# Two heads on 64 partitions each: score matmuls side by side and a ring of three PSUM banks

### What is the reference?

```python
x = x + attn(layernorm(x))           # per core x is 512 x 128; 16 heads of 8 channels
x = x + ffn(layernorm(x))
# attn
q, k, v = proj(x, wq, bq), proj(x, wk, bk), proj(x, wv, bv)
scores = einsum('bhqd,bhkd->bhqk', q, k) / sqrt(8)
bias = rel_bias[relative_position_bucket(key - query)]      # 32 buckets, constant outside a band
attn = softmax(scores + bias)
out = einsum('blc,dc->bld', einsum('bhqk,bhkd->bhqd', attn, v), wo) + bo
# ffn
r = sigmoid(xr @ W_r.T); k = square(relu(xk @ W_k.T)); out = r * (k @ W_v.T)
```

### What does the change do?

- Head a of a pair now has its rows on partitions 64a to 64a+58: 2 shift rows, 9 rows of far-bias constants, 48 score rows. Both passes contract over 59 partitions of one side instead of 96 and 116. The query stack has one slot per pair, not per head, and needs no zeroed rows.
- The constants take part in the maximum pass too. The bias table of a head keeps only its band of 256 columns, with a zone of zeros before it; the fills of `bias_tab` from `near_bias` (2 by ScalarE, 6 by GpSimd) are gone. The constant rows of the key stack are made on VectorE ahead of the loop, not by 8 ScalarE operations in it.
- The band of the second pass has its three parts in two slots of 64 partitions per head, so it takes 8 matmuls per head and unit instead of 4. Matmuls of the two sides stand next to each other in the order of TensorE.
- Maximum tiles and shift transposes take turns in a ring of three PSUM banks, in place of two banks and `ps_misc`.
- The second pass is nine ticks behind, not six; the warming matmuls inside the loop are gone; `band_parts` is made in other steps; the loads of stacks, band and constants are regrouped.

```diff
+SIDE = 64
-MAX_ROWS = 2 * QK_ROWS
-CONST_ROW = SHIFT_ROW + SHIFTS
-EXP_ROWS = CONST_ROW + 2 * CONSTS
+CTRL = SHIFTS + CONSTS
+ROWS = CTRL + QK_ROWS
-ACT_FILLS = 2
+DVE_ZONES = 9
+BAND_SLOTS = 2
-SHIFT_LAG, LOADED_LAG, EXP_LAG = 2, 3, 6
+SHIFT_LAG, LOADED_LAG, EXP_LAG = 3, 3, 9
-FIRST_EXPS = (11, 13, 15, 17, 20, 22, 24, 27)
+FIRST_EXPS = (13, 15, 17, 19)
+MAX_BANKS = 3
-SELECT_TICK, V_TICK, PROJ_BIAS_TICK = 2, 6, 10
+SELECT_TICK, V_TICK, PROJ_BIAS_TICK = 2, 6, 14
...
+        turns = []
+        for t in range(TICKS):
+            if t < MAX_TICKS:
+                turns.append(("max", t))
+            if shift_pair_at(t) is not None:
+                turns.append(("shift", shift_pair_at(t)))
+
+        def turn_bank(kind, n):
+
+            return ps_max[:, turns.index((kind, n)) % MAX_BANKS, :]
...
             def max_scores(n):
...
-                if n >= 2:
-
-                    pe.wait_ge(maxed, n - 1)
+                wait_turn("max", n)
+                side = slice(SIDE * a, SIDE * a + ROWS)
                 for c in range(CHUNKS):
                     first = qb * P + c * CHUNK
-                    mm = pe.matmul(ps_max[n % 2][c * CHUNK:(c + 1) * CHUNK, :],
-                                   q_stack[0:MAX_ROWS, 2 * p + a, first:first + CHUNK], k_stack[0:MAX_ROWS, p, :],
-                                   start=True, stop=True)
+                    mm = pe.matmul(turn_bank("max", n)[c * CHUNK:(c + 1) * CHUNK, :],
+                                   q_stack[side, p, first:first + CHUNK], k_stack[side, p, :], start=True, stop=True)
...
             for t in range(TICKS):
+                starting, scored = exp_unit_at(t), exp_unit_at(t - 1)
                 if t < MAX_TICKS:
                     max_scores(t)
+                if starting is not None:
+                    exp_scores(starting, 0)
+                    exp_band(starting, 0, 0)
+                    exp_scores(starting, 1)
+                elif scored is not None:
+                    exp_band(scored, 1, 0)
+                    exp_band(scored, 0, 1)
+                    exp_band(scored, 1, 1).then_inc(exp_scored, 1)
...
-                if 1 <= t < FIRST_EXPS[0] and t not in SELECT_TICKS and t not in V_TICKS:
-                    keep_warm_chunks(spare_bank)
...
@@ ScalarE, in the loop
-                if t % TILES == 0 and t < MAX_TICKS:
-                    p = t // TILES
-                    nc.scalar.activation(k_stack[MAX_ROWS:EXP_ROWS, p, :], bits(slice(MAX_ROWS, EXP_ROWS), BC_KEYS, LEN),
-                                         ACT.Copy, scale=k_scale[MAX_ROWS:EXP_ROWS, p:p + 1]).then_inc(k_const_ready, 1)
...
@@ VectorE, after the first layer norm
+            dve.wait_ge(const_copied, 1)
+            dve.wait_ge(fc_loaded, 16)
+            const = k_const
+            for less in range(PARTS - 1):
+                chain(nc.vector.tensor_copy(k_const_part[:, :], const[:, :]))
+                chain(nc.vector.scalar_tensor_tensor(k_const_less[less][:, :], k_const_part[:, :],
+                                                     fc_sb[:, FC_MASK + less:FC_MASK + less + 1], const[:, :],
+                                                     ALU.mult, ALU.add))
+                const = k_const_less[less]
+            chain(nc.vector.tensor_copy(k_const_part[:, :], const[:, :]))
+            nc.vector.tensor_scalar(k_scale[:, :], k_const_part[:, :], fc_sb[:, FC_MASK + 2:FC_MASK + 3], None,
+                                    ALU.add).then_inc(k_scale_ready, 1)
+            dve.wait_ge(k_scale_ready, 1)
+            dve.wait_ge(bc_loaded, 16)
+            for p in range(FIRST_PAIRS):
+                nc.vector.tensor_scalar(k_diag[:, p, :], bits(slice(0, P), BC_IDENT, P), k_scale[:, p:p + 1], None,
+                                        ALU.mult).then_inc(k_diag_ready, 1)
+            for p in range(FIRST_PAIRS, PAIRS):
+                nc.vector.tensor_scalar(k_stack[:, p, :], bits(slice(0, P), BC_KEYS, LEN), k_scale[:, p:p + 1], None,
+                                        ALU.mult).then_inc(k_ctrl_ready, 1)
```

More of the change, by code:

```diff
@@ L173, in bit_constants @@
     bits = np.zeros((P, BC_COLS), np.uint16)
-    for r in range(PARTS * CHUNK):
+    for r in range(P):
         bits[r, BC_CHUNK + r % CHUNK] = BF16_ONE
@@ L436, in load_tab, with load_band @@
             def load_tab(p):
-                sp.dma_start(bias_tab[:, 2 * p:2 * p + 2, TAB_BAND:TAB_ZERO], bass.AP(
+                sp.dma_start(bass.AP(bias_tab, 2 * p * TAB_END + TAB_BAND,
+                                     [[TABS, P], [TAB_END, 2], [1, TAB_END - TAB_BAND]]), bass.AP(
                     bias_line_dram.tensor, 2 * p * LINE + TAB_BAND - BAND_AT,
[L439 to L445, removed]
+                    [[1, P], [LINE, 2], [1, TAB_END - TAB_BAND]])).then_inc(tab_loaded[p], 16)
+            def load_band(slot, first, end, loaded):
+                parts_of = range(BAND_SLOTS * slot, min(BAND_SLOTS * (slot + 1), PARTS))
+                for part in parts_of:
+                    for a in range(2):
+                        row = SIDE * a + CHUNK * (part % BAND_SLOTS)
+                        sp.dma_start(band_tab[row:row + CHUNK, slot, first:end, :], bass.AP(
+                            band_line_dram.tensor, (part * HEADS + 2 * first + a) * BAND_LINE,
+                            [[1, CHUNK], [2 * BAND_LINE, end - first], [1, BAND]])
+                            ).then_inc(loaded[slot], 16)
             def write_image(part, t, first, end, written):
@@ L467, in load_shift @@
                 sp.wait_ge(shift_copied, p - FIRST_LOADED + 1)
-                sp.dma_start(q_stack[SHIFT_ROW:SHIFT_ROW + SHIFTS, 2 * p:2 * p + 2, :],
-                             shift_rows[p % 2][:, :]).then_inc(shift_loaded[p % 2], 16)
+                for a in range(2):
+                    sp.dma_start(q_stack[SIDE * a:SIDE * a + SHIFTS, p, :],
+                                 shift_rows[p % 2][a * SHIFTS * NB:(a + 1) * SHIFTS * NB, :]
+                                 ).then_inc(shift_loaded[p % 2], 16)
             def pack_output(g):
@@ L482, in _ @@
             sp.dma_start(sel_bits[0:FIRST_CHANNELS, :], select_bits).then_inc(sel_loaded, 16)
+            for a in range(2):
+                sp.dma_start(q_stack[SIDE * a:SIDE * a + CTRL, FIRST_PAIRS:, :].bitcast(U16), bass.AP(
+                    qconst.tensor, 0, [[LEN, CTRL], [0, PAIRS - FIRST_PAIRS], [1, LEN]])).then_inc(q_const_loaded, 16)
             sp.wait_ge(line_ready, 2)
@@ L515, in _ @@
                     write_image(part, t, NEXT_CHANNELS, P, image_written)
-            load_band(GH, HEADS)
+            for slot in range(BAND_SLOTS):
+                load_band(slot, FIRST_PAIRS, PAIRS, late_band_loaded)
             sp.dma_start(wo_packed[:, :, :], wo_rows).then_inc(wo_loaded, 16)
@@ L544, in keep_warm, with select_k @@
                               start=True, stop=True)
-            def keep_warm_chunks(bank):
+            def select_k(p, part, bank):
                 for c in range(CHUNKS):
[L548 to L554, removed]
-                return mm
@@ L557, in select_q @@
-            def select_q(p, a, part, bank, cols):
-                for c in range(MAX_ROWS // CHUNK):
-                    mm = pe.matmul(bank[c * CHUNK:(c + 1) * CHUNK, cols],
-                                   selection(SEL_Q + ((part * FIRST_PAIRS + p) * 2 + a) * MAX_ROWS, c),
-                                   parts[:, 0, part, cols], start=part == 0, stop=part == PARTS - 1)
-                return mm
+                    mm = pe.matmul(bank[c * CHUNK:(c + 1) * CHUNK, :], selection(SEL_K + (part * FIRST_PAIRS + p) * P, c),
+                                   parts[:, 1, part, :], start=part == 0, stop=part == PARTS - 1 and c % 2 == 1)
@@ new lines, in select_k, with select_q, k_control @@
+                return mm
+            def select_q(p, part, bank, cols):
+                for c in range(CHUNKS):
+                    mm = pe.matmul(bank[c * CHUNK:(c + 1) * CHUNK, cols], selection(SEL_Q + (part * FIRST_PAIRS + p) * P, c),
+                                   parts[:, 0, part, cols], start=part == 0, stop=part == PARTS - 1 and c % 2 == 1)
+                return mm
+            def k_control(p, bank):
+                pe.wait_ge(k_diag_ready, p + 1)
+                for a in range(2):
+                    mm = pe.matmul(bank[SIDE * a:SIDE * a + CHUNK, :], k_diag[:, p, SIDE * a:SIDE * a + CHUNK],
+                                   bits(slice(0, P), BC_KEYS, LEN), start=False, stop=True)
+                return mm
@@ new lines, in q_control, with wait_turn @@
+            def q_control(bank, cols):
+                for a in range(2):
+                    mm = pe.matmul(bank[SIDE * a:SIDE * a + CHUNK, cols], bits(slice(0, P), BC_IDENT + SIDE * a, CHUNK),
+                                   bits(slice(0, P), BC_QUERIES + cols.start, cols.stop - cols.start),
+                                   start=False, stop=True)
+                return mm
```

(96 more changed lines are left out.)

346 lines of the change are left out of this document (140 added, 206 removed).

### Where does the old version spend its time?

One profiled execution on the slowest core, in us unless ns is written; L12 is line 12 of the kernel. 1 busy time (PEld: TensorE's weight loads), 2 busy tenths in 40 slices (PEclk: granted clock), 3 DMA queues, 4 the chain that ended last, 5 costly groups with the idle time before them and its releaser, 6 DMA issues.

```text
span 91.4 us, 3015 instructions; the slowest of 8 cores (89.8 to 91.4 us)
## 1 busy us (share of the span) xinstructions
PE 83.2 (91%) x1224; PEld 47.9 (52%) x1224; DVE 69.7 (76%) x212; ACT 59.1 (65%) x92; POOL 28.6 (31%) x60
## 2 busy tenths in 40 slices
PE   5989899999999899999998999998999999999900
PEld 2233644445635334487534676444684798647800
DVE  4488098998599998989999989999656309884640
ACT  0476492466859998479895598976769940098500
POOL 7998968991071010045013110105100500000000
PEclk9999999999999999999999999999999999999999
DMA  2950855883699879540351460100100000000011
GB/s 52 188 116 10 79 153 121 56 171 78 51 157 318 164 166 227 91 81 22 89 46 27 91 45 8 25 11 5 25 11 0 7 0 0 0 0 0 7 57 61
DMA packets 8957, 6.44 MB, mean 70 GB/s; under 512 B 2829, under 2 KB 8846, under 8 KB 8942
## 3 DMA queue, kind: packets, MB, share of 16 engines
q1 hardware_dynamic: 8606, 6.03, 36.0%
q10 hardware_dynamic: 336, 0.20, 0.7%
HBM read 4.60 MB, written 1.48 MB: 67 GB/s over the span
## 4 chain that ended last, share of the span: by engine, by line
PE 58%; DVE 26%; DMA 4%; ACT 3%; issue 3%; POOL 0%; DVEq 0%; SPq 0%
DVE ps_max L1043 16%; PE ps_max L582 11%; PE ps_out L670 9%; PE ps_exp L635 8%; DMA rb_sb<-rel_bias 4%; PE ps_exp L642 3%; PE ps_max L543 3%; PE ps_exp L559 3%; ACT probs L849 2%; PE ps_max L809 2%; DVE maxes L1043 2%; PE ps_misc L670 2%; PE ps_out L762 2%; PE ps_max L679 2%; PE ps_exp L553 2%
## 5 line engine op out<-in xcount | busy, mean ns | idle before, releaser
L1043 DVE CUSTOM_DVE_ANT_0 ps_max<-ps_max,bias_tab 128x512 f32<-128x512 f32 x64 | 42.8, 712 | 3.3 <-PE ps_max L582 2.2
L849 ACT ACTIVATE probs<-ps_exp 128x1024 f32<-128x1024 f32 x32 | 32.5, 1024 | 9.5 <-PE ps_exp L642 9.2
L582 PE MATMUL ps_max<-k_stack,q_stack 96*32 96x512 bf16 x256 | 27.4, 384 | 1.3 <-DVE maxes L1043 1.0
L635 PE MATMUL ps_exp<-q_stack,k_stack 116*32 116x512 bf16 x256 | 26.7, 381 | 0.3 <-ACT probs L849 0.3
L642 PE MATMUL ps_exp<-band_tab,bc_bits 96*32 96x128 bf16 (+4 forms) x256 | 19.5, 240 | 0.0
L670 PE MATMUL ps_out<-probs,v_sb 128*32 128x256 f32 (+1 forms) x200 | 18.5, 404 | 0.0
L582 PEld LDWEIGHTS ps_max<-k_stack,q_stack 96*32 96x32 bf16 x256 | 7.7, 93 | 13.8 <-DVE maxes L1043 8.8
L642 PEld LDWEIGHTS ps_exp<-band_tab,bc_bits 96*32 96x32 bf16 x256 | 9.5, 97 | 3.4
L635 PEld LDWEIGHTS ps_exp<-q_stack,k_stack 116*32 116x32 bf16 x256 | 9.3, 95 | 3.5 <-ACT probs L849 1.3
L1244 POOL CAST shift_parts<-maxes 128x8 bf16<-128x8 f32 x8 | 1.5, 189 | 26.7 <-issue 16.1
L1043 DVE DVE_READ_ACCUMULATOR2_ANT maxes<- 128x1 f32 x64 | 9.0, 141 | 0.0
(11 more groups left out here) (143 smaller groups left out, 114.3 us busy)
## 6 DMA issues: line engine op xcount, KB each, us to landing
bias_tab<-bias_line_dram SPq DMA_DIRECT2D x8, 128.0 KB, 5.2
k_stack<-k_image SPq DMA_DIRECT2D x6, 96.0 KB, 3.2
q_stack<-q_image SPq DMA_DIRECT2D x12, 48.0 KB, 2.0
band_tab<-band_line_dram SPq DMA_DIRECT2D x3, 180.0 KB, 5.0
q_stack<-qconst SPq DMA_DIRECT2D x2, 144.0 KB
w_sb<-weights SPq DMA_DIRECT2D x2, 128.0 KB, 3.3
y<-y_sb SPq DMA_DIRECT2D x2, 128.0 KB, 2.2
k_image<-parts SPq DMA_DIRECT2D x1, 192.0 KB, 5.0
```

What stands on the lines that cost most here:

```text
L582: mm = pe.matmul(ps_max[n % 2][c * CHUNK:(c + 1) * CHUNK, :], q_stack[0:MAX_ROWS, 2 * p + a, first:first + CHUNK], k_stack[0:MAX_ROWS, p, ...
L635: pe.matmul(ps_exp[e % 2][c * CHUNK:(c + 1) * CHUNK, a, :], k_stack[0:EXP_ROWS, p, first:first + CHUNK], q_stack[0:EXP_ROWS, 2 * p + a, :] ...
L849: nc.scalar.activation(probs[g % 2][:, p % 2, :, kb, :], ps_exp[e % 2][:, :, :], ACT.Exp).then_inc(exped, 1)
L1043: nc.vector.tensor_tensor_reduce(ps_max[n % 2][:, :], ps_max[n % 2][:, :], window, 1.0, -3.0e38, ALU.add, ALU.max, maxes[p % 2][:, a, qb:q ...
```

### How fast was the old version?

| | |
|---|---|
| time, median of 3 runs | 93.82 us (93.36 to 94.23) |
| span of the profiled execution | 91.4 us on its slowest core (89.8 to 91.4) |
| PE busy | 83.2 us (91%), 1224 matmuls |
| VectorE (DVE) busy | 69.7 us (76%) |
| ScalarE (ACT) busy | 59.1 us (65%) |
| GpSimd (POOL) busy | 28.6 us (31%) |
| granted TensorE clock | 1.00 in nearly the whole span |

### Did it help?

Change in run time: +11.4%.

| | before | after |
|---|---|---|
| time, median of 5 runs | 93.82 us (93.12 to 94.23) | 104.25 us (104.19 to 104.32) |
| ratio after to before | | 1.114 (95% interval 1.106 to 1.123) |
| span of the profiled execution, slowest core | 91.4 us | 102.4 us |
| span, other cores | 89.8 to 91.2 us | 93.9 to 102.0 us |
| mean granted TensorE clock of the cores | 0.99 to 1.00 | 0.83 to 0.96 |

The kernel became slower by 10.4 us; 92.7 us, faster by 1 us, was forecast. In each of the five executions after, one or two cores, not always the same, have a span of 101.6 to 102.5 us at a mean clock of 0.83 to 0.85, and the others 93 to 98 us at 0.91 to 0.98. The slowest sets the time.

What follows compares the result with a forecast made beforehand. VectorE was taken to bound the ticks where the change acts. The terms summed as 93.8 - 2.2 + 0.5 + 0.4 + 0.2 = 92.7 us, range 90.8 to 94.8.

Steps and rivals of the forecast that it cites:

- the main term of the sum: VectorE's idle time before the maximum tiles: about 2.2 of 3.3 us won back if TensorE drops well under VectorE.
- The worst case that it named: Matmuls of the two sides don't overlap, and the start has its full delay of 2 us: about 95.5 us.
- the full 2 us in the start: Start delay before the projection's results are used, taken as 2 us in the slow case instead of 0.5 us.
- the terms of 0.4 and 0.2 us: Loaded pairs wanted up to 1.5 us earlier cost 0.4 us; the longer lag at the end costs 0.2 us.
- the band's 0.1 us per unit: Second pass: without overlap of the sides, the doubled band matmuls cost TensorE some 0.1 us per unit.
- VectorE bounds the ticks, and the sides overlap so that TensorE gets under it: Two ticks: TensorE about 1.4 us against VectorE's 1.3 to 1.5; if sides overlap, TensorE drops well under VectorE.
- 2.2 us back in the maximum tiles: The 64 maximum tiles: about 2.2 of 3.3 us idle time back, not more, as VectorE's tiles stay as long.
- three rounds of sums and their spreading: VectorE work counted within the 64 maximum tiles: some 1.6 us each, raising 42 us to nearly 47.
- Start 0.5 us later: VectorE's added start work, estimated at 2.6 to 5 us, goes into a hole of 2.81 us: 0.5 us delay.
- Loaded pairs come too late by 0.4 us: Loaded pairs are wanted up to 1.5 us earlier while the transfers stay as many: 0.4 us.
- End 0.2 us longer: After the last maximum, one more exponential of 1.02 us, partly hidden in the last shifts' pause: 0.2 us.

### Why was the prediction wrong?

**Main cause.** TensorE's granted clock falls to 0.50 (1.2 GHz) twice, in holes that the change makes on TensorE, and VectorE, which makes the maximum tiles, then waits for score matmuls: its idle time ahead of these tiles rose from 3.3 to 12.2 us. The slowest core ran at 0.50 from 14.0 to 41.3 us and again from 44.7 to 51.6 us, and took 102.4 us against 91.4. With both holes filled with idle matmuls (zeros into a bank that isn't in use; ten in the start and a group of four in each of five ticks) and nothing else changed, the clock of the profiled execution stayed at 0.99 to 1.00 on every core, that of the others at 0.96 or more, and the time was 96.77 us (1.036 of before) instead of 104.25 us (1.114). The difference of the ratios, 0.078 of 93.3 us, is 7.3 us, some 70% of the loss. With the start alone filled it was 97.98 us. With the ticks alone filled it was 104.85 us, and there the one execution in four in which no core kept the first fall for long took 98.47 us. So the first fall is the one that counts for the slowest core. The remaining 3.4 us are left with both holes filled.

The step that failed is the main term of the sum, 2.2 us of VectorE's idle time won back because TensorE gets ahead. It rests on matmuls that cost in the change what they cost before: the clock of 1.00 in the rows of before was taken as given, and a fall of it was put at nothing without a reason. On the slowest core this idle time grew by 8.9 us. The prediction never asked what TensorE would do with the time that it saves and with the time that VectorE's new work makes it wait. The worst case that it named was that matmuls of the two sides don't overlap, at 95.5 us; they do overlap, and the time is above that case too. The 95.5 us don't follow from its own terms either: with nothing won back, the full 2 us in the start and the terms of 0.4 and 0.2 us the time would be 96.4 us, before the band's 0.1 us per unit.

- *First hole.* TensorE waits between the first and the second group of selection matmuls, which build the first pair's stacks, while VectorE prepares constants: 3.10 us idle on the slowest core, then 0.50.
- *Second hole.* In ticks 20 to 24 no unit of the second pass starts (the first four are done, the fifth comes at tick 25, by the lag of nine), and four score chunks per tick leave TensorE 57% busy (2.28 of 4 us at 32 to 36 us on core 1); in the next 4 us the clock is 0.54. Before, those ticks had second-pass matmuls in them.
- The Trainium skill, "TensorE: Matmul & The Clock Gate", Part 1 ("The HAM clock gate"), says that a throttled clock is the default and activity releases it, with 1.2 and 2.4 GHz as the two levels. By that rule a lighter TensorE load can slow the matmuls that are left; the traces agree as to the falls, with 0.50 after the holes and 0.99 to 1.00 on every core of the profiled execution with both filled. They agree less as to the release: on the slowest core TensorE was busy for 25.2 of the 27.3 us of the first fall.

What makes one core keep the first fall is open. The length of the hole isn't it: in the change's profiled execution a core with 2.28 us of idle time stayed at 0.50 for 23.9 us, and one with 3.15 us kept 1.00 until 27.5 us.

Point by point, what was predicted:

- *VectorE bounds the ticks, and the sides overlap so that TensorE gets under it.* The overlap is right: four maximum chunks, eight chunks of the second pass and four band matmuls take 0.31 us until the next ones start, where before eight score chunks took 0.44 us. The Trainium skill, "TensorEngine Tiling (Array Packing)", "Key Properties", says that different tiles of the array can execute in parallel; the trace agrees. But a TensorE that is under VectorE waits for it, and that is part of the second hole.
- *2.2 us back in the maximum tiles.* With both holes filled, the best core went from the first to the 64th tile in 47.5 instead of 48.9 us, 1.4 us less, and the median of the cores in 49.4 us, 0.5 us more. The gain is there in ticks 8 to 16 (5.3 instead of 6.6 us) and after tick 40 (17.9 instead of 18.8 us). It is given back in ticks 0 to 8 (7.0 instead of 6.0 us, where tiles wait in part for ScalarE's stacks), in ticks 16 to 24 (5.9 instead of 5.5 us) and, on most cores, between ticks 24 and 40, where TensorE stops for up to 1.04 us without waiting for a semaphore. These stops end 1.3 to 1.5 us after a late transfer on the instruction queue; that TensorE waits for instructions there is argued, not tested. The working of this term also counts three rounds of sums and their spreading within the 64 tiles; there are two, 3.3 us in all.
- *Start 0.5 us later.* 2.2 us (17.77 instead of 15.60 us, with both holes filled). The work was estimated at 2.6 to 5 us and took 5.2 us in the change, so the 0.5 us lay at the low end of the prediction's own range. The six 128x512 copies took 1.7 us, the six chained small operations and two diagonals 3.5 us. With GpSimd's memsets running, operations of 128x8 took up to 0.92 us, beside 0.16 us for one without them. The Trainium skill, "SBUF — State Buffer", "Who interferes with whom", says that VectorE's copies and `tensor_scalar` in two-port modes and GpSimd exclude each other for a whole instruction; the rows agree with that, but no run here took the memsets away. Moving the six copies behind the first tiles brought the first tile 1 to 2 us earlier; the time was 96.12 instead of 96.77 us, within the noise.
- *Loaded pairs come too late by 0.4 us.* Not seen: with both holes filled tile 16, the first that needs a loaded stack, follows its neighbours without a gap.
- *End 0.2 us longer.* 0.9 us from the 64th tile to VectorE's last operations, on every core: after the pause for the last shifts seven exponentials of 1.02 us follow instead of six, and nothing of it was caught up. The prediction left out that the stores of y end 0.8 us sooner after these operations.

With both holes filled the median core is thus 2.17 + 0.47 + 0.92 - 0.84 = 2.7 us slower (93.6 against 90.9 us of span). The cores also lie further apart, so that the slowest is 3.4 us slower (94.8 against 91.4 us), as the measured ratio has it. Even without the clock the forecast of a gain would have missed. No run changed the lag of nine ticks, the 64-row sides or the ring of three banks alone, so these 3.4 us are placed by stretch, not by cause.

### What carries over to other kernels?

When a change takes load off TensorE or makes it wait, look for stretches in which it will be little busy, on every core, and ask what the matmuls of the next stretch cost at half clock; a resource made faster than the bottleneck isn't free slack if its speed depends on being used. Filler matmuls belong where the new holes are, and the slowest of eight cores decides: look at the clock of all cores by stretch, since the mean and the typical core hide a fall that one core in eight has.

### What did the runs show of the hardware?

- Holes at the same place had very different effects: with the ticks alone filled, the clock was back after 3.4 us on four cores and after 6.8 and 10.2 us on two, and on another it stayed at 0.50 for 27.3 us while TensorE was busy for nearly all of that time. In the kernel before with 18 more VectorE copies in the start, a longer hole (5.03 us) was followed by at most 10.2 us at 0.50.
- A busy share alone doesn't tell a fall: with both holes filled and VectorE's copies moved behind the first tiles, core 6 fell to 0.83 on average in a stretch of 4 us where TensorE was busy for 3.37 us, and to 0.50 in the next.
- With a denser filling of both holes, six of eight cores of one execution were granted 0.65 to 0.85 for nearly the whole span, and two showed 1.00 yet took 143.5 us. On one of these two the score matmuls of the first pass took 576 ns on average, against 384 ns on a core that held 1.00 in the lighter filling, while ScalarE's exponentials took 1019 ns as ever. So a recorded 1.00 has to be checked against the matmuls' own durations.
- With both holes filled, TensorE stopped in the middle of a group of matmuls with no semaphore to wait for: 0.21 to 1.04 us, ten times between ticks 24 and 40 on six cores, each time until 1.3 to 1.5 us after a 16 KB transfer on the instruction queue had landed.
